# Graph layer with experts: the one-hot matrix held still, the gathered rows streamed 256 wide

**Profiler page.** How to read it: one execution, slowest core, us unless ns; L and a number is a source line. 1 busy time by engine, 2 the same in 40 slices (tenths; PEclk the granted TensorE clock), 3 DMA queues, 4 the chain that set the end, 5 groups by cost and what they waited for, 6 DMA issues and landing times.

```text
span 3643.2 us, 71322 instructions
## 1 busy us (share of the span) xinstructions
PE 3134.7 (86%) x18778; PEld 2799.0 (77%) x18778; DVE 2262.5 (62%) x6102; ACT 817.8 (22%) x1575; POOL 2078.2 (57%) x2825
## 2 busy tenths in 40 slices
PE   0069898667889999998999999999999989999987
PEld 0048777666888888887988889788888878888775
DVE  4846565766676666667666666766666666656422
ACT  0023232100022222222222222222222222222333
POOL 0056666777776666666666666666666666666100
PEclk9769999888999999999999999999999999999999
DMA  6368888878888787878878787787878879787522
GB/s 192 122 196 289 286 286 287 250 237 240 269 262 261 230 270 230 257 236 245 267 236 268 227 264 243 242 275 227 269 228 262 253 231 281 224 266 240 184 92 81
DMA packets 647516, 865.75 MB, mean 238 GB/s; under 512 B 63831, under 2 KB 524197, under 8 KB 646816
## 3 DMA queue, kind: packets, MB, share of 16 engines
q1 hardware_dynamic: 511092, 550.00, 47.6%
q0 software_dynamic: 95776, 262.27, 24.9%
q10 hardware_dynamic: 40140, 47.81, 3.9%
HBM read 552.23 MB, written 316.84 MB: 239 GB/s over the span
## 4 chain that ended last, share of the span: by engine, by line
PE 65%; DVE 14%; issue 10%; DMA 6%; SPq 2%; DVEq 1%; POOL 1%; ACT 1%; POOLq 0%; ACTq 0%
PE PS L1726 64%; DVE steps L1344 6%; DMA steps<-normed_nodes,steps 5%; DVE steps L1305 1%; DVE steps L1233 1%; POOL steps L769 1%; DVE feed L1040 1%; PE PS L1795 1%; DVE lnr L1040 1%; SPq L416 1%; DMA mixbuf<-in_x_dram 1%; DMA steps<-edge_records,colc 1%; SPq L361 0%; DVE h_low L1040 0%; DVE feed L1654 0%
## 5 line engine op out<-in xcount | busy, mean ns | idle before, releaser
L769 POOL DMA_INDIRECT steps<-normed_nodes,steps x1968 | 1960.0, 996 | 1044.9 <-POOL hold L767 399.0
L1344 DVE SCALAR_TENSOR_TENSOR steps<-steps,PS 128x256 f32<-128x256 f32 x1968 | 942.6, 479 | 1014.2 <-PE PS L1726 968.5
L1726 PE MATMUL PS<-steps 128*128 128x128 f32 x7872 | 1182.7, 286 | 214.9 <-DVE steps L1344 86.9
L1726 PEld LDWEIGHTS PS<-steps 128*128 128x128 f32 x7872 | 1066.0, 197 | 311.3 <-issue 109.4
L958 ACT ACTIVATE feed<-PS,bnc 128x512 f32<-128x512 f32 x416 | 321.8, 774 | 717.1 <-PE PS L1726 711.4
L1726 PE MATMUL PS<-bases_s,feed 128*128 128x256 f32 x1664 | 441.1, 408 | 0.0
L1726 PEld LDWEIGHTS PS<-bases_s,feed 128*128 128x128 f32 x1664 | 414.7, 334 | 4.8
L1305 DVE TENSOR_TENSOR steps<-steps 128x512 f32<-128x512 f32 x495 | 339.0, 685 | 0.0
L1726 PE MATMUL PS<-w_one,feed 128*128 128x256 f32 (+1 forms) x1028 | 312.9, 432 | 5.3 <-issue 5.3
L957 ACT ACTIVATE h_high<-PS,bnc 128x512 fp32r<-128x512 f32 x208 | 161.7, 777 | 558.0 <-PE PS L1726 550.5
L1726 PE MATMUL PS<-x1t_high,split_in 128*128 128x512 f32 x832 | 273.2, 451 | 0.0
(11 more groups left out here) (211 smaller groups left out, 2862.9 us busy)
## 6 DMA issues: line engine op xcount, KB each, us to landing
step_sums<-steps SPq DMA_DIRECT2D x492, 512.0 KB
split_in<-expert_split SPq DMA_DIRECT2D x104, 1024.0 KB
feed<-step_sums SPq DMA_DIRECT2D x416, 128.0 KB
steps<-step_types SPq DMA_DIRECT2D x126, 256.0 KB
steps<-normed_nodes,steps POOLq DMA_INDIRECT x1968
mixbuf<-mix_hidden SPq DMA_DIRECT2D x53, 256.0 KB
w_zero<-in_L_ffn_Wo_dram SPq DMA_DIRECT2D x52, 256.0 KB, 4.7
w_one<-in_L_ffn_Wo_dram SPq DMA_DIRECT2D x52, 256.0 KB
```

The lines of the kernel that those rows point to most:

```text
L769: pool.indirect_dma_start(out=ring[:, k, :], out_offset=None, in_=xnD, in_offset=bass.IndirectOffsetOnAxis(ap=idxc[:, u, k:k + 1], axis=0) ...
L1344: dve.scalar_tensor_tensor(acc[:, k % ACCR, :], acc[:, (k - 1) % ACCR, :], keepc[:, k:k + 1], PS[:, a:a + C], ALU.mult, ALU.add).then_inc( ...
L1726: return pe.matmul(o, a, b, start=start, stop=stop)
```

**Old kernel.**

| | before |
|---|---|
| median of three runs | 3649.32 us (3642.28 to 3661.97) |
| the profiled execution, and its span | 3644.92 us, 3643.2 us |
| TensorE matmuls busy | 3134.7 us, 86% |
| TensorE weight loads busy (beside the matmuls) | 2799.0 us, 77% |
| VectorE busy | 2262.5 us, 62% |
| ScalarE busy | 817.8 us, 22% |
| GpSimd busy | 2078.2 us, 57% |
| chain that ended last | TensorE 65%, VectorE 14%, issue 10%, DMA 6% |
| mean DMA rate, and its highest slices | 238 GB/s, 286 to 289 GB/s |

**Computes.**

```python
xn = _layernorm(x, axis=-1)
weight = jnp.einsum('rb,bio->rio', w_comp, bases)     # 32 relations, 8 bases
xw = jnp.einsum('ni,rio->nro', xn, weight)
msg = xw[src, rel_type] * norm
out = jax.nn.relu(jax.ops.segment_sum(msg, dst, num_segments=N))
x = x + out + mix(xn)
x = x + experts(_layernorm(x))   # sum over e of w[e] * (relu(bn(relu(bn(x@W1))@W2)) @ Wo + bo)
```

**Patch.** The step's product is turned: the one-hot matrix is the stationary operand and the 256 features move in one matmul, where the features were stationary in two halves and the matrix moved 128 wide. The sums so have the destinations and bases on the partitions. Before the combine they are therefore transposed on TensorE in four parts per tile (two halves of the groups, u, by two halves of the features, h), and ScalarE copies each part from PSUM into an order in which a base's 128 columns lie together. The loads of the sums are split in two halves with their own places. The new parts use the two PSUM banks of the experts' hidden layers, with waits in both directions. GpSimd's small memset comes ahead of each fourth gather and not of each second.

```diff
+PART = ((12, 13), (4, 5))
...
-        at_in = ffn(2 * 8 * C).rearrange("p (u h g n) -> p u h g n", u=2, h=KH, g=8)
+        at_in = ffn(8 * C).rearrange("p (u g n) -> p u g n", u=2, g=4)
+        agg = ffn(8 * C).rearrange("p (h b n) -> p h b n", h=KH, b=BASES)
...
-            def load_agg(b, j, sup):
-                u = j % 2
-                sp.load(lregs, last_row[0:1, bass.ds((sup * SUP + j) * 8, 8)])
-                wait_apart(sp, "b_mm", LEAD + SUP * b + j - 1)
-                for g in range(8):
+            def load_agg(b, j, u, sup):
+                sp.load(lregs, last_row[0:1, bass.ds((sup * SUP + j) * 8 + 4 * u, 4)])
+                if not (isinstance(b, int) and b == 0 and j == 0):
+                    wait_apart(sp, "b_part", LEAD + 4 * (SUP * b + j) + 2 * u - 2)
+                for g in range(4):
                     t = sp.snap(lregs[g], min_val=0, max_val=ITERS * UN)
-                    sp.dma_start(at_in[:, u, :, g, :], stepD[bass.ds(t, 1), :, :].rearrange("a p (h n) -> p (a h) n", h=KH)
+                    sp.dma_start(at_in[:, u, g, :], stepD[bass.ds(t, 1), :, :].rearrange("a p n -> p (a n)")
                                  ).then_inc(sem(f"at_in{u}"), 16)
...
                     if prep and i == 0 and k == 4:
                         kept(it0 if it0 is not None else ITERS)
-                        load_agg(b, 0, s[2])
+                        load_agg(b, 0, 0, s[2])
                     if prep and i == 0 and k == 8:
-                        load_agg(b, 1, s[2])
-                    if prep and i in (1, 2) and k == 13:
-                        load_agg(b, i + 1, s[2])
+                        load_agg(b, 0, 1, s[2])
+                    if prep and i + 1 in COMB[1:] and k == 14:
+                        load_agg(b, COMB.index(i + 1), 0, s[2])
+                    if prep and i in COMB[1:] and k == 0:
+                        load_agg(b, COMB.index(i), 1, s[2])
...
-                    if calm is not None and k % 2 == 0:
+                    if calm is not None and k % 4 == 0:
                         pool.memset(hold[:, :], 0.0).then_inc(sem("held"), 1)
-                        wait_apart(pool, "held", calm * (UN // 2) + k // 2 + 1)
+                        wait_apart(pool, "held", calm * (UN // 4) + k // 4 + 1)
...
+            def agg_part(b, j, u, h):
+                act.wait_ge(sem("b_part"), LEAD + 4 * (SUP * b + j) + 2 * u + h + 1)
+                if u == 0 and h == 0:
+                    act.wait_ge(sem("b_mm"), LEAD + SUP * b + j)
+                act.copy(agg[:, h, :, u * P // 2:(u + 1) * P // 2],
+                         bank(B_L + h).rearrange("p (n b) -> p b n", b=BASES)).then_inc(sem("b_agg"), 1)
...
+                    for u in range(2):
+                        if prep and i + 1 - u in COMB and k - 1 in PART[u]:
+                            agg_part(b, COMB.index(i + 1 - u), u, PART[u].index(k - 1))
...
                 sel = selm[:, k // BATCH, k % BATCH, :, :].rearrange("p n b -> p (n b)")
-                for h in range(KH):
-                    a = slot(k) + h * P
-                    last = mm(PS[:, a:a + P], ring[:, k, h * P:(h + 1) * P], sel)
-                last.then_inc(sem("mm_done"), 1)
+                mm(PS[:, slot(k):slot(k) + C], sel, ring[:, k, :]).then_inc(sem("mm_done"), 1)
...
+            def turn_part(b, j, u, h, fed, e):
+
+                n = SUP * b + j
+                if h == 0:
+                    pe.wait_ge(sem(f"at_in{u}"), 64 * (n + 1))
+                pe.wait_ge(sem("b_agg"), LEAD + 4 * n + 2 * u + h - 1)
+                if fed is not None:
+                    pe.wait_ge(sem(f"f_h{2 - u}"), LEAD + 2 * EXPERTS * fed + 2 * e + h + 1)
+                for g in range(4):
+                    last = pe.transpose(bank(B_L + h, g * P, (g + 1) * P), at_in[:, u, g, h * P:(h + 1) * P], ident[:, :])
+                last.then_inc(sem("b_part"), 1)
+
             def combine(b, j, part):
 
                 if part == 0:
-                    pe.wait_ge(sem(f"at_in{j % 2}"), 128 * (2 * b + j // 2 + 1))
+                    pe.wait_ge(sem("b_agg"), LEAD + 4 * (SUP * b + j) + 4)
...
-                agg = at_in[:, j % 2, :, :, :].rearrange("p h g (n b) -> p h (g n) b", b=BASES)
                 for a in range(2 * part, 2 * part + 2):
                     for h in range(KH):
-                        last = mm(bank(B_ONE, P, P + C), agg[:, h, :, a], bases_s[:, a, h, :],
+                        last = mm(bank(B_ONE, P, P + C), agg[:, h, a, :], bases_s[:, a, h, :],
...
                             if r in (0, 1):
+                                if prep and e in COMB:
+                                    pe.wait_ge(sem("b_agg"), LEAD + 4 * (SUP * b + COMB.index(e)) + r + 1)
                                 first(fed, e, r)
                             if r in (9, 10):
+                                if prep and e in COMB:
+                                    pe.wait_ge(sem("b_agg"), LEAD + 4 * (SUP * b + COMB.index(e)) + r - 9 + 3)
                                 second(fed, e, r - 9)
...
+                    for u in range(2):
+                        if prep and i + 1 - u in COMB and k in PART[u]:
+                            turn_part(b, COMB.index(i + 1 - u), u, PART[u].index(k), fed, i)
```

More of the change, by code:

```diff
@@ L343, in gps_layer @@
             "pe": ("m1_kv", "m1_acc", "m1_w1", "m1_query", "m2_w1", "m2_wm", "m2_w2", "m2_tm", "m2_tn", "m2_msg",
-                   "coef_mm", "fld_tp", "f_l1", "f_l2", "f_l3", "b_mm", "b_tp", "r_lg"),
+                   "coef_mm", "fld_tp", "b_part", "f_l1", "f_l2", "f_l3", "b_mm", "b_tp", "r_lg"),
             "dve": ("m1_k", "m1_q", "m1_plus", "m1_low", "m2_z", "m2_sum", "m2_mo", "m2_base", "coef_ready",
@@ L347, in gps_layer @@
             "act": ("m1_xt", "m1_parts", "m1_v", "m1_hid", "m1_qparts", "m2_n1", "m2_nt", "m2_h", "table_cp",
-                    "b_xt", "x_high", "f_h1", "f_h2", "r_exp"),
+                    "b_agg", "b_xt", "x_high", "f_h1", "f_h2", "r_exp"),
         }
@@ L511, in _ @@
             oregs = [sp.alloc_register(f"super{k}") for k in range(2)]
-            lregs = [sp.alloc_register(f"last{k}") for k in range(8)]
+            lregs = [sp.alloc_register(f"last{k}") for k in range(4)]
             def keep_steps(it, k):
@@ L829, in _ @@
                               ).then_inc(sem("bases_in"), 16)
-            act.wait_ge(sem("bn_tp"), 1)
-            act.copy(bnc[:, :, :].rearrange("p a e -> p (a e)"), bank(3, 0, 8 * EXPERTS)).then_inc(sem("bnc_ready"), 1)
+            act.wait_ge(sem("count_sum"), 3)
+            act.copy(bnc[:, :, :].rearrange("p a e -> p (a e)"), bank(3, 0, 8 * EXPERTS)).then_inc(sem("act_set"), 1)
             with act.Fori(0, SB // 4) as i:
@@ L905, in _ @@
             act.activation(lnr[:, :, 1], ones[:, 0:2], ACT.Sqrt).then_inc(sem("act_set"), 1)
-            act.wait_ge(sem("act_set"), 1)
+            act.wait_ge(sem("act_set"), 2)
             def root(n, name, which):
@@ L1754, in _ @@
                                     ident[0:2 * EXPERTS, 0:2 * EXPERTS])
-            last.then_inc(sem("bn_tp"), 1)
+            last.then_inc(sem("count_sum"), 1)
             with pe.Fori(0, SB // 4) as i:
@@ L1772, in _ @@
             pe.wait_ge(sem("w_in"), 16 * 18)
-            pe.wait_ge(sem("bnc_ready"), 1)
+            pe.wait_ge(sem("act_set"), 1)
             pe.wait_ge(sem("table_cp"), LEAD + SB)
@@ L1867, in _ @@
             pe.wait_ge(sem("m1_qparts"), LEAD + 2 * TILES)
-            pe.wait_ge(sem("act_set"), 1)
+            pe.wait_ge(sem("act_set"), 2)
             def mix_msg(n):
```

**Effect.** The kernel now needs 13.0% more time.

The changed kernel takes 4122.38 us (median of eight runs, 4111.54 to 4128.29), the kernel before 3648.34 us beside it: a ratio of 1.1296, 95% interval 1.1277 to 1.1315. It is slower by 474 us. The prediction had the side, but not the size: 4122 lies above its range of 3740 to 4030.

What follows compares the result with a forecast made beforehand. The prediction took TensorE to bound the kernel in the middle of the run. Savings of 60 and 43 us against 92 us of transposes made about nothing; 270 us of waits led to 3910 us, range 3740 to 4030.

Steps and rivals of the forecast that it cites:

- the side: Whole kernel: slower by over 0.5%, chance 0.85; within 0.5%, 0.04; faster by over 0.5%, 0.11.
- TensorE stands 7 us, 39 times: 270 us: Tiles 1 to 3 of a block: TensorE waits at k = 12 for aggregates issued at k = 14, 270 us in all.
- GpSimd's fewer stops free an engine that TensorE does not wait for: GpSimd's stops ahead of gathers: having fewer frees only GpSimd; no gain in time was counted.
- 30 ns a step, 60 us: Step's product, 256 columns once instead of 128 twice: saves an estimated 30 ns a step, 60 us in 1968 steps.
- The combine and the transposes: Combine's matmuls fall from 408 to 382 ns, saving 43 us; new transposes at 0.11 us each cost 92 us.
- together about nothing: TensorE's streaming: 60 us saved in steps, 43 us saved in the combine and 92 us of transposes about cancel.
- the 382 of the forecast: Combine's matmuls with contiguous weights: records fall from 408 to 382 ns, as another 256-wide product, 43 us in 1664.

**Why the prediction had the side right and the size wrong.**

**The main cause.** The kernel got slower because SyncE issues the loads of the aggregates (a tile's sums, loaded back to be transposed) too late for the engine that turns them: the first half at step k = 14 of an iteration, for transposes at k = 12 of the same iteration. In the 12 blocks of the run (four tiles of 128 nodes each; for tile 0 the loads stand elsewhere) TensorE stood 577 us in place of 153. With the loads moved to k = 2 and k = 8 of that iteration, and nothing else changed, the kernel took 3548.9 us in place of 4122.4. The prediction named this wait as what decides, and that held: the three iterations of a block in which these parts are turned grew by 14 to 18 us, and no other grew.

**The term that was mis-sized: "TensorE stands 7 us, 39 times: 270 us".** The count was right: 36 such waits in the 12 blocks and 3 behind the last step. Their length was not: in the blocks 12.3 us at tile 1, 15.3 at tile 2 and 11.8 at tile 3 on the mean, 473 us together. The pieces that the prediction named, 1.9 us until SyncE has issued the loads ahead, about 2 us for the four loads and 8.8 us for the data in the queue, come to 12.7 us one behind the other. The step that failed is the one from there to 7 us: the prediction doesn't say what covers the rest, and the wait came out near the full sum. At tile 1 TensorE stopped 0.8 us after the issue of the store ahead of these loads and started again 13.1 us after it. The data did begin to move while SyncE still issued, but slower than taken: the 2560 KB are 2.62 MB, 9.2 us at the 286 GB/s that the prediction took from the profile of the kernel before, and over the 13.1 us they moved at 200 GB/s. SyncE must also see step 11 accumulated before it stores, and at tile 2 that came 1.7 us later than at tile 1. The 1 MB of expert weights ahead was the smaller part: in the first block, which loads none, the waits still took 11.8, 12.1 and 8.5 us, and with the weights issued behind the aggregates, where most of them were moved beside these, the kernel took 4014.8 us.

**What the term left out: the clock.** Behind a wait TensorE works at half its clock for some microseconds (granted 0.50 over 2.8 us of work behind a wait of 12.3 us, 1.00 before it and after; four transposes took 0.88 us there and 0.43 us before). All 36 waits in the blocks end at 0.50. The 12 blocks lost 551 us against the run with both halves early. TensorE stood 467 us more in them, and 214 us of its work fell into stretches at 0.50, against 53 us; at half the clock half of the difference is lost, 81 us (an estimate), or 2.2 us a wait. The two account for 548 of the 551 us. Shorter waits cost more for their length: with the first half of the loads early and the second not, 36 waits of 3.4 us on the mean went with 239 us of work at 0.50. The Trainium skill's page "TensorE: Matmul & The Clock Gate", section "HAM oscillation — how this bites in real kernels", tells of the like: waits for DMA between short stretches of matmuls have the clock throttled again each time. The trace agrees, with its 0.50 behind each wait.

**"GpSimd's fewer stops free an engine that TensorE does not wait for": wrong.** It was read from a window in the middle, and there it holds. A stop is the memset with the wait behind it, ahead of a gather. In the first stage of the kernel before (272 steps), GpSimd's line of gathers and stops held TensorE up: 1.68 us a step with a stop ahead of each second gather, and 1.45 us with one ahead of each fourth, where TensorE is busy 317 of 320 us and sets the pace itself. The kernel before with this part alone took 3599.1 us, 53 us less. Without it the slowdown would have been about a ninth larger.

**"30 ns a step, 60 us": twice too large.** This was to be the gain of one product of 256 columns over two of 128. With the wide product made narrow again, in the turned layout and with the first half of the loads early, the time was 3751.5 us against 3747.5 us, within the noise. The traces show a gain of 14 ns a step in the first stage, where TensorE stands equally little in both, and about 15 ns in the blocks once standing and low clock are taken out: 28 us in 1968 steps, an estimate.

**The combine and the transposes: right in their prices, and "together about nothing" held.** The combine's matmuls fell from 408 to 379 ns, the 382 of the forecast nearly to the digit, and four transposes take 0.43 us, 0.11 each. Taken without the time that TensorE stands and without half of its work at 0.50 (an estimate), the 12 blocks are 2320 us of work in the kernel before and in the kernel after, 2317 with both halves early and 2319 in the kernel before with fewer stops.

That the turned kernel with its loads in time is still 50 us faster than the kernel before with the same fewer stops is therefore not streaming, and nothing in the prediction foresaw it. Its blocks are 64 us shorter, of which 15 are lost again behind the last step. Of the 64 us 46 are standing, and 16 the clock (work at 0.50 fell from 85 to 53 us). Most of the standing is one stop of 2.4 to 4.7 us in ten of the blocks, soon after their start and ahead of a product of x1t_low, 37 us in all; in the turned kernels it is gone (1500 to 3000 us, first the kernel before with fewer stops, then the one with both halves early):

```profile
L1726 PE MATMUL PS<-x1t_low,split_in 128*128 128x512 f32 x224 | 73.8, 412 | 24.9 <-issue 24.9
L1742 PE MATMUL PS<-x1t_low,split_in 128*128 128x512 f32 x232 | 74.9, 405 | 0.0
```

Why it is gone stays open: it is gone with the step's product narrow too, so the number of the step's matmuls is not it.

**A late load can hide another.** With only the first half early the kernel took 3747.5 us, because the second half, issued at k = 0 for transposes at k = 4, was late as well: 36 waits, 121 us. In the changed kernel the stall ahead of it had emptied SyncE's queue: 7.4 us from issue to use were enough there at tile 1, and 9.9 us were needed here. The prediction did not name it.

**What to carry to other kernels.**

Where a load is issued by an engine that follows the steps, read the place of the issue against the place of the use in the program's order, and count back from the use: what the issuer must have seen, what it issues before, what is queued, how long the data take. If that is later than the use, the engine that bounds the kernel pays all of it, and pays again in the clock. If the pieces of an estimate come one behind the other, add them up, and take off only what you can name. When one late load is mended, look for the next one that its stall had covered; and before calling an engine free, look at each stage and not at the middle of the run.

**What the runs showed of the hardware.**

A wait of 11.8 to 15.3 us cost TensorE about 2.2 us more than itself, since the work behind it ran at a granted clock of 0.50, the lower of the two levels; a wait of 3.4 us on the mean, with the first half of the loads early, cost about 2.6 us more (both estimates from the work at 0.50: 214 and 239 us against 53 us, over 36 waits).

A load that was issued behind others in one queue did not wait here until they were done. With the 1 MB of expert weights issued behind the four loads of the aggregates, about 190 of its 256 packets had begun when TensorE started on what the four had brought; at tile 1 that was 5.4 us after the last issue, in place of 6.9 us with the weights ahead. The Trainium skill's page "DMA: Bandwidth & Descriptors", section "Queues, rings and completion order", says that each DMA engine takes a ring's descriptors in order. No run here shows the engines one by one; over all of them together the order did not keep the later load's packets behind the earlier ones', and the gain was far below the 3.7 us that the megabyte takes at 286 GB/s, the rate of the fullest slices of the kernel before.

Weight loads with a stride show on the matmul: the combine's product, with weights 8 elements apart, then side by side, in the kernels before and after (weight loads over the whole run):

```profile
L1726 PEld LDWEIGHTS PS<-bases_s,feed 128*128 128x128 f32 x1664 | 414.7, 334 | 4.8
```

```profile
L1742 PEld LDWEIGHTS PS<-bases_s,feed 128*128 128x128 f32 x1664 | 316.4, 190 | 50.5 <-ACT feed L971 3.7
```

The loads fell from 334 to 190 ns, and the matmuls beside them from 408 to 379 ns; halving the loads of 190 to 200 ns together with the step's matmuls, from two 128 wide to one 256 wide, brought 14 ns a step in the first stage. In the combine the place of the weights and who wrote them changed together; that the stride is the reason is argued, not shown.
